# An x product in four 64x64 pieces, with the work on y divided anew between ScalarE and VectorE

**Trace summary.** How to read it: one execution, slowest core, us unless ns; L and a number is a source line. 1 busy time by engine, 2 the same in 40 slices (tenths; PEclk the granted TensorE clock), 3 DMA queues, 4 the chain that set the end, 5 groups by cost and what they waited for, 6 DMA issues and landing times.

```text
span 2454.7 us, 66116 instructions
## 1 busy us (share of the span) xinstructions
PE 2369.0 (97%) x19080; PEld 1968.0 (80%) x19080; DVE 2027.7 (83%) x3307; ACT 1739.4 (71%) x2971; POOL 546.1 (22%) x1042
## 2 busy tenths in 40 slices
PE   7999999999999999699999999999999999999994
PEld 7999999999999999577777777777767667677672
DVE  4888888888888888488888888888888888888884
ACT  5777777777777777377777777677767667677674
POOL 0000000000000000033333333343343334333344
PEclk9999999999999999899999999999999999999996
DMA  5566565565555555688888788888888878788875
GB/s 172 172 173 177 180 177 172 173 175 180 179 172 173 176 178 169 159 230 243 235 240 246 239 242 245 239 245 245 243 242 244 235 234 251 230 248 242 231 213 120
DMA packets 260576, 511.92 MB, mean 209 GB/s; under 512 B 44723, under 2 KB 78131, under 8 KB 260555
## 3 DMA queue, kind: packets, MB, share of 16 engines
q1 hardware_dynamic: 210731, 375.55, 54.9%
q0 software_dynamic: 49824, 136.12, 16.6%
HBM read 340.83 MB, written 170.66 MB: 208 GB/s over the span
## 4 chain that ended last, share of the span: by engine, by line
PE 41%; DMA 40%; issue 13%; POOLq 2%; SPq 2%; DVE 1%; POOL 1%; ACT 0%; DVEq 0%; ACTq 0%
DMA out_dram<-z 39%; PE banks L443 19%; PE banks L458 19%; POOLq L413 1%; PE banks L504 1%; PE banks L491 1%; PE banks L509 1%; SPq L348 1%; POOL out_dram L413 1%; DMA m_scratch<-m_out 1%; DVE z L852 0%; PE banks L521 0%; DMA y<-in_x_dram 0%; SPq L325 0%; ACT q_hi L631 0%
## 5 line engine op out<-in xcount | busy, mean ns | idle before, releaser
L413 POOL DMA_DIRECT2D out_dram<-z x1038 | 545.9, 526 | 1903.5 <-ACT z L652 1179.3
L652 ACT ACTIVATE z<-z,lnb_col,lnw_col 128x512 f32<-128x512 f32 x520 | 423.6, 816 | 352.0 <-DVE z L852 351.6
L509 PE MATMUL banks<-up_w,q_hi 88*128 88x170 f32 (+1 forms) x1560 | 567.9, 399 | 0.0
L504 PE MATMUL banks<-x_rows,w_blk 128*128 128x512 f32 x1040 | 532.9, 594 | 11.3 <-DVE y L801 11.1
L443 PE MATMUL banks<-bands,y 128*128 128x134 f32 x4096 | 504.9, 281 | 12.8 <-DMA y<-in_x_dram 12.8
L458 PE MATMUL banks<-bands,x_rows 128*88 128x67 f32 x6144 | 499.5, 242 | 0.2 <-ACT z L577 0.2
L443 PEld LDWEIGHTS banks<-bands,y 128*128 128x128 f32 x4096 | 486.8, 191 | 13.0 <-issue 7.2
L458 PEld LDWEIGHTS banks<-bands,x_rows 128*88 128x88 f32 x6144 | 495.5, 158 | 0.4 <-ACT z L577 0.4
L491 PE MATMUL banks<-w_rows,m_rows 128*88 128x128 f32 x3120 | 437.8, 276 | 25.1 <-DMA m_rows<-m_scratch 12.7
L491 PEld LDWEIGHTS banks<-w_rows,m_rows 128*88 128x88 f32 x3120 | 352.8, 157 | 133.5 <-issue 67.9
L808 DVE TENSOR_TENSOR q_lo<-banks,q_hi 88x384 fp32r<-88x384 f32 x520 | 287.3, 552 | 197.4 <-ACT q_hi L631 190.4
(11 more groups left out here) (38 smaller groups left out, 1904.8 us busy)
## 6 DMA issues: line engine op xcount, KB each, us to landing
x_rows<-in_x_dram SPq DMA_DIRECT2D x1040, 128.0 KB, 4.2
out_dram<-z POOLq DMA_DIRECT2D x1038, 128.0 KB, 3.8
y<-in_x_dram SPq DMA_DIRECT2D x128, 1024.0 KB, 5.9
m_rows<-m_scratch SPq DMA_DIRECT2D x260, 259.0 KB, 4.0
m_scratch<-m_out SPq DMA_DIRECT2D x256, 89.0 KB
m_scratch<-m_out SPq DMA_DIRECT2D x128, 43.5 KB
m_scratch<-m_out SPq DMA_DIRECT2D x128, 40.5 KB
x_rows<-in_spread_dram SPq DMA_DIRECT2D x1, 512.0 KB
```

What stands on the lines that cost most here:

```text
L413: pool.dma_start(out[b, :, bass.ds(low + g, 1), :].rearrange("c h w -> c (h w)"), z[g * C:(g + 1) * C, u, t, :]).then_inc(z_stored[b], 32 ...
L504: nc.tensor.matmul(o, w_blk[:].rearrange("p g c -> p (g c)"), x_rows[:, u, b, r, :], start=True, stop=False, skip_group_check=True)
L509: last = nc.tensor.matmul(o[:, w0:w0 + n], part[:, k % 2, s, :], up_w[:, w0:w0 + n], start=False, stop=(s == 2 and part is q_lo), skip_gro ...
L652: nc.scalar.activation(zt, zt, ACT.Relu, scale=lnw_col[:], bias=lnb_col[:]).then_inc(relu_done[k % TPS // RG], 16)
```

**Starting point.**

- time, median of 3: 2463.57 us (2450.23 to 2463.97)
- profiled execution's own time: 2456.34 us
- its span in the trace: 2454.7 us

**Reference program.**

```python
B, C, H, W = x.shape                      # 2, 64, 512, 512, float32
aW, dW = _dwt_last(x)                     # db4 wavelet, 8 taps, stride 2
_, u_LH = _dwt_axis(aW, -2)
u_HL, _ = _dwt_axis(dW, -2)
gm = jnp.sqrt(u_LH ** 2 + u_HL ** 2 + 1e-08)
g = 1.0 / (1.0 + gm ** 2 / _K ** 2)
up = lambda t: jax.image.resize(t, (B, C, H, W), method='linear')
u_k = x + up(g * u_LH) + up(g * u_HL)
y = jnp.einsum('bchw,oc->bohw', u_k, conv_w) + conv_b[None, :, None, None]
t = jnp.moveaxis(y, 1, -1)                # layer norm over the 64 channels
mu = jnp.mean(t, axis=-1, keepdims=True)
var = jnp.mean((t - mu) ** 2, axis=-1, keepdims=True)
t = (t - mu) / jnp.sqrt(var + _LN_EPS) * ln_w + ln_b
return jnp.moveaxis(jax.nn.relu(t), -1, 1)
```

**Change tried.** The x product of a tile was one matmul with a 128x128 block-diagonal weight (`w_blk`), two rows of x on the two halves of the partitions. Now the two rows of one tile lie beside each other on one half of the partitions and the next tile's two rows on the other half, and every second tile four matmuls with 64x64 weights fill the two tiles' banks. y has four PSUM banks in place of two; the variance and the spread have one each in place of two. ScalarE squares y straight from PSUM and copies it to SBUF times ln_w; VectorE, which copied y before, adds ln_b and takes the maximum with zero after its multiply. The x loads move two image rows in one transfer.

```diff
-        x_rows = sb("x_rows", [P, 2, B, RG, W])
+        x_rows = sb("x_rows", [P, 2, B, RG // 2, 2, W])
...
-            return banks[:, 2 + t % 2, :]
+            return banks[:, 2 + t % 4, :]
...
-            return banks[:, 4 + step % 2, :]
+        v_bank = banks[:, 6, :]
...
-            return banks[:, 6 + t % 2, :]
+        bc_bank = banks[:, 7, :]
...
-                for g in range(2):
-                    sp.dma_start(x_rows[g * C:(g + 1) * C, u, b, r, :],
-                                 x[b, :, bass.ds(low + g, 1), :].rearrange("c h w -> c (h w)")).then_inc(xr_landed[u][b], 16)
+                sp.dma_start(x_rows[r % 2 * C:(r % 2 + 1) * C, u, b, r // 2],
+                             x[b, :, bass.ds(low, 2), :]).then_inc(xr_landed[u][b], 16)
...
+            def conv_x_ready(p, k):
 
                 u, b, r = k // TPS, k % TPS // RG, k % RG
                 if r == 0:
-                    pe.wait_ge(xr_landed[u][b], 2 * 16 * RG * p + 2 * 16 * RG)
-                if not (isinstance(p, int) and p == 0 and k < 2):
-                    pe.wait_ge(y_copied, 2 * TPS * p + k - 1)
+                    pe.wait_ge(xr_landed[u][b], 16 * RG * p + 16 * RG)
+                if not (isinstance(p, int) and p == 0 and k < 4):
+                    pe.wait_ge(y_copied, 2 * TPS * p + k - 2)
+
+            def conv_x(k):
+
+                u, b, r = k // TPS, k % TPS // RG, k % RG
+                for g in range(2):
+                    for t in range(2):
+                        rows = slice(t * C, (t + 1) * C)
+                        nc.tensor.matmul(y_bank(k + t)[g * C:(g + 1) * C, :], w_cent[rows, :],
+                                         x_rows[rows, u, b, r // 2, g, :],
+                                         start=True, stop=False, skip_group_check=True)
+
+            def up(p, k):
+
                 o = y_bank(k)
-                nc.tensor.matmul(o, w_blk[:].rearrange("p g c -> p (g c)"), x_rows[:, u, b, r, :],
-                                 start=True, stop=False, skip_group_check=True)
                 pe.wait_ge(q_copied, 2 * TPS * p + k + 1)
...
-                if v == 0 and not (isinstance(p, int) and p == 0):
-                    pe.wait_ge(var_done, 2 * p + k // TPS - 1)
+                if v == 0 and not (isinstance(p, int) and p == 0 and k < TPS):
+                    pe.wait_ge(var_done, 2 * p + k // TPS)
...
-                if not (first and k < 2):
-                    pe.wait_ge(norm_done, 2 * TPS * p + k - 1)
-                nc.tensor.matmul(bc_bank(k), spread_sel[:, t, :], r_parts[:, u, :],
+                if not (first and k < 1):
+                    pe.wait_ge(norm_done, 2 * TPS * p + k)
+                nc.tensor.matmul(bc_bank, spread_sel[:, t, :], r_parts[:, u, :],
                                  start=True, stop=True).then_inc(bc_done, 1)
...
+                    if k % 2 == 0:
+                        conv_x_ready(p, k)
                     if not (last and k == tiles - 1):
                         conv_m(p, k + 1)
+                    if k % 2 == 0:
+                        conv_x(k)
                     if not (first and k < LAG):
                         spread(p, k - LAG, first)
-                    conv(p, k)
+                    up(p, k)
...
             def square_y(p, k):
-                act.wait_ge(y_copied, 2 * TPS * p + k + 1)
+                act.wait_ge(y_done, 2 * TPS * p + k + 1)
...
-                nc.scalar.activation(y_sq[:, k % (2 * VB), :], y[:, k // TPS, k % TPS, :], ACT.Square
+                nc.scalar.activation(y_sq[:, k % (2 * VB), :], y_bank(k), ACT.Square, bias=b_cent[:]
                                      ).then_inc(ysq_done, 1)
+                if not (isinstance(p, int) and p == 0):
+                    act.wait_ge(norm_done, 2 * TPS * p + k - 2 * TPS + 1)
+                nc.scalar.activation(y[:, k // TPS, k % TPS, :], y_bank(k), ACT.Identity, scale=lnw_col[:],
+                                     bias=b_scaled[:]).then_inc(y_copied, 1)
...
-            def relu(p, k):
-                act.wait_ge(norm_done, 2 * TPS * p + k + 1)
-                zt = z_tile(k)
-                nc.scalar.activation(zt, zt, ACT.Relu, scale=lnw_col[:], bias=lnb_col[:]
-                                 ).then_inc(relu_done[k % TPS // RG], 16)
...
+            nc.vector.tensor_tensor(b_scaled[:], b_cent[:], lnw_col[:], ALU.mult).then_inc(ready, 1)
...
-            def copy_y(p, k):
-                dve.wait_ge(y_done, 2 * TPS * p + k + 1)
-                if k % TPS == 0 and not (isinstance(p, int) and p == 0):
-                    dve.wait_ge(ysq_done, 2 * TPS * p + k - TPS)
-                nc.vector.tensor_scalar(y[:, k // TPS, k % TPS, :], y_bank(k), b_cent[:], None,
-                                        ALU.add).then_inc(y_copied, 1)
+            def relu(p, k):
+                dve.wait_ge(norm_done, 2 * TPS * p + k + 1)
+                zt = z_tile(k)
+                nc.vector.tensor_scalar(zt, zt, lnb_col[:], 0.0, ALU.add, ALU.max
+                                        ).then_inc(relu_done[k % TPS // RG], 16)
...
                 dve.wait_ge(bc_done, 2 * TPS * p + k + 1)
+                dve.wait_ge(y_copied, 2 * TPS * p + k + 1)
...
-                    copy_y(p, k)
+                    if k >= LAG:
+                        relu(p, k - LAG)
+                    elif not first:
+                        relu(p - 1, k - LAG + 2 * TPS)
```

More of the change, by code:

```diff
@@ L168, in build @@
         w_cent = sb("w_cent", [P, C])
-        w_blk = sb("w_blk", [P, 2, C])
         b_rows = sb("b_rows", [P, C])
@@ L173, in build @@
         b_cent = sb("b_cent", [P, 1])
+        b_scaled = sb("b_scaled", [P, 1])
         lnw_col = sb("lnw_col", [P, 1])
@@ L284, in y_bank @@
         def y_bank(t):
-            return banks[:, 2 + t % 2, :]
-        def v_bank(step):
-            return banks[:, 4 + step % 2, :]
+            return banks[:, 2 + t % 4, :]
+        v_bank = banks[:, 6, :]
         def z_tile(k):
             return z[:, k // TPS % 2, k % TPS, :]
-        def bc_bank(t):
-            return banks[:, 6 + t % 2, :]
+        bc_bank = banks[:, 7, :]
         @block.sync
@@ L494, in conv_m @@
                 last.then_inc(q_done, 1)
-            def conv(p, k):
+            def conv_x_ready(p, k):
                 u, b, r = k // TPS, k % TPS // RG, k % RG
                 if r == 0:
-                    pe.wait_ge(xr_landed[u][b], 2 * 16 * RG * p + 2 * 16 * RG)
-                if not (isinstance(p, int) and p == 0 and k < 2):
-                    pe.wait_ge(y_copied, 2 * TPS * p + k - 1)
+                    pe.wait_ge(xr_landed[u][b], 16 * RG * p + 16 * RG)
[10 more added lines that the diff above has]
+            def up(p, k):
                 o = y_bank(k)
-                nc.tensor.matmul(o, w_blk[:].rearrange("p g c -> p (g c)"), x_rows[:, u, b, r, :],
-                                 start=True, stop=False, skip_group_check=True)
                 pe.wait_ge(q_copied, 2 * TPS * p + k + 1)
@@ L516, in variances @@
                 pe.wait_ge(ysq_done, 2 * TPS * p + k + VB)
-                if v == 0 and not (isinstance(p, int) and p == 0):
-                    pe.wait_ge(var_done, 2 * p + k // TPS - 1)
+                if v == 0 and not (isinstance(p, int) and p == 0 and k < TPS):
+                    pe.wait_ge(var_done, 2 * p + k // TPS)
                 for t in range(VB):
                     rows = slice(P // VB * t, P // VB * (t + 1))
-                    last = nc.tensor.matmul(v_bank(u)[rows, :], mean_sel[:, v, :], y_sq[:, (k + t) % (2 * VB), :],
+                    last = nc.tensor.matmul(v_bank[rows, :], mean_sel[:, v, :], y_sq[:, (k + t) % (2 * VB), :],
                                             start=(v == 0), stop=(v == TPS // VB - 1))
@@ L644, in first_rsqrt @@
                     act.wait_ge(rstd_done, n)
-                nc.scalar.activation(lvar[:], v_bank(u), ACT.Ln, bias=ln_eps[:]).then_inc(lvar_done, 1)
+                nc.scalar.activation(lvar[:], v_bank, ACT.Ln, bias=ln_eps[:]).then_inc(lvar_done, 1)
                 act.wait_ge(lvar_done, n + 1)
                 nc.scalar.activation(r_try[:], lvar[:], ACT.Exp, scale=-0.5).then_inc(rtry_done, 1)
-            def relu(p, k):
-                act.wait_ge(norm_done, 2 * TPS * p + k + 1)
-                zt = z_tile(k)
-                nc.scalar.activation(zt, zt, ACT.Relu, scale=lnw_col[:], bias=lnb_col[:]
-                                 ).then_inc(relu_done[k % TPS // RG], 16)
             def trip(p, first=False, last=False):
@@ L665, in trip @@
                         square_y(p - 1, 2 * TPS - 1)
[L666 to L669, removed]
             act.wait_ge(ready, WREADY)
@@ L678, in _ @@
             first_rsqrt(STEPS - 1, 0, False)
-            for k in range(TPS - LAG, TPS):
-                relu(TRIPS, k)
         @block.vector
@@ L686, in _ @@
             nc.vector.memset(ln_eps[:], LN_EPS)
-            nc.vector.memset(w_blk[:], 0.0)
```

(6 more changed lines are left out.)

**Effect.** The edit cost 0.81% of the run time.

The changed kernel took 2482.83 us (median of 10 runs, 2470.24 to 2488.01) against 2461.63 us (10 runs) for the kernel before, compared in one set of runs: a ratio of 1.0081 (95% interval 1.006 to 1.0103). The forecast was 2335 us.

The account below looks back on a forecast made before the run. TensorE was taken to bound the second stage; of 213 us saved there, with stores able to give up only about 140 us and ScalarE nearly full, 130 us was expected: 2335 us, between 2270 and 2450 us.

Parts of the forecast that it names:

- TensorE bounds it: Second stage, about 1425 us for 520 tiles, 2.7 us each: TensorE nearly always busy, waiting for almost nothing.
- Their queue waited 0.27 us per tile for results: Second-stage stores: only this wait and some idle issue time can go, about 140 us; 1.17 us waits for earlier stores.
- in longer pieces, which should help them slightly: Second-stage x loads: the same bytes moved in longer pieces, a slight help, no size given.
- 0.41 us less per tile, 213 us in all: TensorE's x product: if the new pieces overlap, two tiles cost one tile's 0.82 us.
- 130 us of its 213: Whole kernel: the part of TensorE's 213 us saving expected to arrive, giving 2335 us.
- the forecast's worry over full engines: Second stage: ScalarE at about 2.15 us per tile, close below TensorE's new 2.3 us, should delay a few upsamplings.
- The single spread bank: TensorE's spread: with the fuller ScalarE it adds waits if pieces do not overlap, about 2500 us; slower by over 1%: 0.10.
- the slower side: x pieces on different array rows do not overlap, a pair needs the old time or more, about 2500 us; chance 0.10.

**Why the prediction was wrong.**

**The main cause.** The forecast was 2335 us, and the kernel took 2482.83 us against 2461.63 us. TensorE's work did get shorter, but the second stage ends when its stores do, and their pace did not improve. Each tile's store waits until the store before it in the same image has landed, so only two chains are in flight. In the kernel before they were already a little slower than TensorE: results ran from 5.5 tiles ahead of the stores at 1200 us to 12 tiles ahead later. With four chains in flight (each store waiting for the one two tiles back, and the tiles stored at rows of their own, not where they belong) the changed kernel took 2364.8 us and the kernel before 2432.18 us, where the kernel before as it was took 2450.15 us in the same set. Hence with the stores out of the way the change saves 67 us, and with two chains none of it arrives: VectorE's multiply waits until a store has freed one of the 16 z slots (97.1 us in 800 us, where it was 12.8 us), TensorE waits for the multiply, and the time per tile is 2.78 us (288 tiles in 800 us) where it was 2.72 us (294).

**"TensorE bounds it": the step that failed.** The prediction took a TensorE that was busy nearly all the time for the bound. It was one of two that were level: without the stores' limit it needs 2.68 us per tile (299 tiles in 800 us with four chains), and with two chains of stores a tile took 2.72 us. The page before said so in its chain that ended last: 39% of the span was the stores' landings, more than all of TensorE's second stage in it. That line was not used.

**"Their queue waited 0.27 us per tile for results".** The prediction read 79.8 us of waits put down to ScalarE's last operation as time that a faster TensorE could give back, and derived about 140 us mostly from it. Counting shows that it could not: at 1900 us the kernel before had multiplied 319 tiles and stored 309, so results lay ready ten tiles deep, and what the store's instruction waited for was the landing of an earlier one. (The stores alternate between the two images, which by itself needs results at most four tiles ahead.) A wait for several semaphores is put down to the last that the profile saw. In the changed kernel with four chains the lag is 2 tiles, and there the same row is a real wait for results (367.2 us, and 7.3 us for landings).

**The x loads "in longer pieces, which should help them slightly": the wrong sign.** One load of two rows, in 4 KB pieces, in place of two of one row cost about 1%: with one-row loads the changed kernel took 0.9984 of the time of the kernel before (0.9958 to 1.001), with the two-row loads 1.0081 in another set. The bytes are the same. What changed is the stores' share of the DMA engines' time, 16.6% before, 19.7% after, 17.5% with one-row loads, for the same 136.12 MB: a store packet held its engine longer on average, which in two serial chains would slow the pace. These loads are why the result is slower and not level. The Trainium skill, page "DMA: Bandwidth & Descriptors", section "Queues, rings and completion order", says that a DMA engine takes turns between queues and drains a whole packet, a group of descriptors, from one of them before it switches. By that rule a store would wait longer where the x packets ahead of it are longer, and the three shares fit that; but no run here shows the turns, nor that the page's packets are those that the profile counts. With four chains the share is 15.5% in the kernel before (one-row loads) and 17.6% in the changed kernel (two-row loads), and there the stores are hardly on the chain that ended last (1% is DMA's in each). Why the longer loads slow the stores in two chains, and whether the packet's or the transfer's size does it, stays open.

**"0.41 us less per tile, 213 us in all": right mechanism, wrong size.** The forecast was that the four 64x64 pieces of two tiles would overlap and cost what one tile's product did, 0.82 us. They do overlap: their eight instructions take 1.02 us, where the two instructions of one tile's product took 0.86 us on the chain that ended last. But that is more than 0.82 us, and the spread behind them goes from 0.23 to 0.43 us. That is (1.72 - 1.22) / 2 = 0.25 us per tile, 130 us for 520 tiles. (That the forecast, too, counted on 130 us of its 213 is chance.) The Trainium skill, page "TensorEngine Tiling (Array Packing)", section "Tiling Modes", says that a change of tiling mode drains the array; the longer spread behind the pieces fits that, and so does the product by m, which takes 0.82 us right behind the variance's pieces and 0.66 us otherwise. Of the 130 us, 67 us were measured with four chains: 2.55 us per tile (314 in 800 us) against 2.68 us. In the chain there 8% is VectorE's and 4% ScalarE's, against 1% and 0% in the kernel before with four chains, which is the forecast's worry over full engines, on VectorE above all. But with the spread moved behind the upsampling the chain was 94% TensorE's and 2% VectorE's, and the time the same (2362.83 us): the upsampling right behind the pieces then took 0.84 us in place of 0.64 us. So taking VectorE out of the chain in this way brought nothing back, and where the other 63 us went stays open.

**"The single spread bank", which would "add waits".** It was named as part of the way to the slower side, and it is not the main cause here. In the kernel before, one spread bank alone cost 3.3% (2533.55 us). In the changed kernel, moving the spread behind the upsampling left it slower than the kernel before with two chains of stores (1.004, 1.0015 to 1.0065, in its set, against 1.0081, 1.006 to 1.0103, in the first) and left the time as it was with four (2364.8 and 2362.83 us). Up to half of the 0.8% may hang on the bank; a changed kernel with two spread banks was not tried.

**What was right.** The new square took 688 ns (0.69 us forecast), the copy 774 ns (0.82 us), and VectorE's add and maximum 484 ns, no dearer than the 740 ns copy that it replaced.

**What to carry to other kernels.**

An engine that is busy all the time is not proof that it sets the pace: count what the producer has finished and what the consumer has finished at the same moment, and where results pile up, the consumer leads, whatever the row of waits names. Before shortening the busiest engine, look at the chain that ended last for a serial loop (here a store that waits for the landing of the one before), and try the change with that loop opened. A transfer made longer for the sake of one queue may slow another queue that runs one transfer at a time.

**What was not expected of the hardware.**

- The store queue's packets took 14% more engine time (7826 against 6845 us, the same 49824 packets) when nothing but the x loads of another queue went from one row to two.
- Eight instructions in 64x64 pieces took 1.02 us, where two full ones took 0.86 us, and lengthened the next full matmul from 0.23 to 0.43 us.
- One PSUM bank in place of two for a matmul that VectorE reads at once cost 83 us (2533.55 against 2450.15 us), in a kernel whose TensorE had hardly waited before.
- The kernel before, paced by its stores, took 2461.63, 2450.15 and 2497.84 us in three sets of runs, the last two on two different chips; the two changed kernels with four chains took 2364.8 and 2362.83 us in the last two of them.
